# Output weights folded into the value projection of the last phase, and a rotated first phase

**Profiler page.** The page is one execution under the profiler, slowest core; times in us unless marked ns, Lnnn a source line. Parts: engine busy times, 40 slices in busy tenths (PEclk is TensorE's granted clock), DMA queues, the critical chain, the costliest instruction groups (busy, mean ns, idle before and its releaser), DMA issues.

```text
span 2614.4 us, 59113 instructions
## 1 busy us (share of the span) xinstructions
PE 2236.5 (86%) x17770; PEld 1837.9 (70%) x17770; DVE 1737.4 (66%) x4077; ACT 1539.8 (59%) x4488; POOL 1172.3 (45%) x1375
## 2 busy tenths in 40 slices
PE   4688888888888888859995899999999999999996
PEld 2576676766677666738994777777777777777774
DVE  4567766677666777643333677787777777777873
ACT  4466666656666666613332767777666666677760
POOL 3244444444444444422223555555555555555541
PEclk9789989999988999979997999999999999999996
DMA  2643434443334433327873011111111111111121
GB/s 81 180 113 113 113 113 113 113 113 110 112 110 113 108 102 103 110 82 211 230 230 91 22 30 40 28 30 38 40 40 40 36 40 30 39 40 30 29 26 41
DMA packets 326350, 221.13 MB, mean 85 GB/s; under 512 B 31328, under 2 KB 303776, under 8 KB 326304
## 3 DMA queue, kind: packets, MB, share of 16 engines
q1 hardware_dynamic: 311936, 174.14, 24.3%
q0 software_dynamic: 14368, 46.42, 6.6%
HBM read 189.80 MB, written 34.22 MB: 86 GB/s over the span
## 4 chain that ended last, share of the span: by engine, by line
PE 35%; issue 30%; POOL 18%; DVE 9%; DMA 4%; ACT 1%; SPq 1%; POOLq 1%; DVEq 0%; ACTq 0%
POOL xs L822 5%; PE PD L1776 4%; PE PM L1785 4%; PE PA L1933 3%; POOL v_sb L797 3%; DMA ws<-cw_rows 3%; PE PD L2060 3%; POOL rst L761 2%; PE PA L2074 2%; PE PD L2074 2%; PE PD L1806 2%; DVE v_sb L1209 2%; POOL er L910 2%; PE PD L1700 2%; DVE xn_F L1167 1%
## 5 line engine op out<-in xcount | busy, mean ns | idle before, releaser
L910 POOL TENSOR_TENSOR er<-er,rrc 128x480 f32<-128x480 f32 x256 | 259.2, 1018 | 411.0 <-DVE rrc L1368 411.0
L1059 ACT ACTIVATE er<-er,nmx 128x120 f32<-128x120 f32 x1024 | 389.0, 384 | 58.0 <-DVE nmx L1325 57.3
L1011 ACT ACTIVATE er<-er,zk 120x128 f32<-120x128 f32 x1024 | 307.0, 387 | 145.9 <-DMA er<-scratch 145.5
L1776 PE MATMUL PD<-pT_hid,v_sb 120*64 120x128 f32 x3840 | 275.2, 290 | 58.6 <-DVE pT_hid L1272 42.5
L1776 PEld LDWEIGHTS PD<-pT_hid,v_sb 120*64 120x64 f32 x3840 | 218.8, 143 | 90.1 <-DVE pT_hid L1272 45.8
L797 POOL TENSOR_TENSOR v_sb<-v_sb,rkh 120x1024 f32<-120x1024 f32 x64 | 119.7, 1901 | 208.5 <-DVE sel L1512 199.1
L1059 ACT ACTIVATION_READ_ACCUMULATOR er<-er,nmx 128x1 f32 x1024 | 195.1, 191 | 0.0
L1272 DVE SCALAR_TENSOR_TENSOR pT_hid<-er,PD 120x512 f32<-120x512 f32 x256 | 163.3, 683 | 43.5 <-PE PD L1796 30.5
L1785 PE MATMUL PM<-wout_sb,oT 128*128 128x128 f32 x1024 | 153.3, 299 | 41.0 <-DVE oT L1281 40.6
L1304 DVE COPY v_sb<-PD 120x512 f32<-120x512 f32 x128 | 88.3, 692 | 134.5 <-PE PD L1704 132.8
L1321 DVE TENSOR_TENSOR er<-PD,mask_sum 128x480 f32<-128x480 f32 x256 | 164.4, 642 | 18.0 <-PE PD L1807 16.1
(11 more groups left out here) (316 smaller groups left out, 6261.2 us busy)
## 6 DMA issues: line engine op xcount, KB each, us to landing
er<-scratch SPq DMA_DIRECT2D x256, 240.0 KB, 5.3
ab<-scratch SPq DMA_DIRECT2D x256, 128.0 KB
ws<-w_all POOLq DMA_DIRECT2D x74, 384.0 KB, 3.5
ws<-cw_rows SPq DMA_DIRECT2D x64, 256.0 KB, 5.0
xs_in<-xs SPq DMA_DIRECT2D x75, 128.0 KB, 3.4
ys<-ys_sb SPq DMA_DIRECT2D x74, 128.0 KB, 2.4
x_in<-x_kept SPq DMA_DIRECT2D x17, 256.0 KB, 2.6
x_in<-x SPq DMA_DIRECT2D x16, 256.0 KB, 3.1
```

The costliest lines, as they stand in the source:

```text
L910: pool.tensor_tensor(blk, blk, rrc[:, n % RING, :].unsqueeze(2).broadcast_to([128, HB, SC]), ALU.mult).then_inc(pnorm, 1)
L1011: last = nc.scalar.activation(row, row, ACT.Tanh, bias=zk[:, head:head + 1])
L1059: last = nc.scalar.activation(row, row, ACT.Exp, bias=nmx[:, n % RING, i:i + 1], scale=-1.0, accum_out=rsm[:, n % RING, i:i + 1])
L1776: last = pe.matmul(dst[64 * (i % 2):64 * (i % 2) + 64, (i // 2) * S:(i // 2 + 1) * S], v_sb[:, b, h * DH:(h + 1) * DH], pT[:, (2 * k + i % ...
```

**Starting point.**

- profiled execution, span: 2615.97 us, 2614.4 us
- TensorE busy, mean granted clock: 2236.5 us (86%), 0.927
- VectorE, ScalarE, GpSimd busy: 66%, 59%, 45%
- DMA, whole span: 221.13 MB, mean 85 GB/s
- TensorE busy per 140 us, first phase (600 to 740): 116.58 us
- TensorE busy per 140 us, last phase (1900 to 2040): 131.05 us
- TensorE's named waits in 1550 to 2500, five lines: 17.7, 17.3, 11.7, 10.2 and 7.5 us

**Computes.**

```python
# layer 0
attn = (f_q @ f_k.T) / (norm(f_q) * norm(f_k) + COS_EPS)      # per head
x = x + tanh(g) * ((attn @ f_v).reshape(n, H * DH) @ W_out + b_out)
x = x + tanh(g) * (shared(x) + sum over top 2 experts of p_e * expert_e(x))
# layer 1
V = (ctx @ Wv + bv)                                            # 16 heads of 64
w = softmax(where(causal, Q @ K.T / 8, -inf))                  # per head
x = x + tanh(g) * ((w @ V).reshape(n, H * D) @ Wo + bo)
x = x + tanh(g) * (routed(x) + shared(x))
```

**Patch.** In the last phase each head's value weights are multiplied on the chip with its output weights, once, in stage RT (16 products of 128x64 and 64x128, kept as high and low parts `wvo_hi`, `wvo_lo`). The value projection then gives 2048 columns a batch (16 tiles of 120x512 a group instead of 8), two batches at a time in the room of `v_sb`; tiles 8 to 15 are projected within their own group. Probabilities times these are summed over the 16 heads in PM, and head outputs, their copies and the output projection go. In the first phase the first four blocks of the next group (LEAD) stand ahead of the placing (P) and the storing (W), the shared expert's hidden rows ahead of the ranking, key turns wait for their own batch's values, and the counting has two matmuls instead of fourteen. In stage RT the zero stores are split over two queues. At the turn keys and values (KV) stand ahead of G, queries (QS) behind it, and one gather's indices are made earlier.

```diff
-T_LAG, AV_LAG = 6, 8
+T_LAG, AV_LAG = 6, 7
+LEAD = 4
-QK_AT = {17: (0,), 18: (1,), 19: (2,), 20: (3,), 22: (4,), 24: (5, 6, 7)}
-V_AT = {19: (0,), 20: (1,), 21: (2, 3), 23: (4,)}
+QK_AT = {18: (0,), 19: (1,), 20: (2,), 21: (3,), 22: (4,), 24: (5, 6, 7)}
+V_OWN = {11: (8, 9), 13: (10, 11), 15: (12, 13), 16: (14,)}
+V_LAST, V_LAST_AT = 15, 17
+V_AT = {19: (0,), 20: (1,), 21: (2,), 22: (3,)}
...
-    (1, [("N", 0), ("L0A", 0), ("KT", 0), ("Q", 0)]),
-    (G - 1, [("N", 1), ("L0B", 0), ("L0A", 1), ("F0K", 0), ("Q", 1), ("F0Y", 0), ("W", 0)]),
-    (1, [("L0B", G - 1), ("F0", G - 1), ("F0Y", G - 1), ("W", G - 1), ("RT", 0), ("XF", 0)]),
+    (1, [("N", 0), ("L0A", 0), ("KT", 0), ("Q", 0), ("LEAD", 0)]),
+    (G - 1, [("N", 1), ("L0B", 0), ("L0A", 1), ("F0K", 0), ("Q", 1), ("F0Y", 0), ("LEAD", 1), ("P", 0), ("W", 0)]),
+    (1, [("L0B", G - 1), ("F0", G - 1), ("F0Y", G - 1), ("P", G - 1), ("W", G - 1), ("RT", 0), ("XF", 0), ("H", 0), ("L", 0)]),
     (X_TRIPS, [("X", 0)]),
-    (1, [("XL", 0), ("H", 0), ("G", 0), ("H", 1), ("QA", 0), ("QB", 0)]),
-    (1, [("G", 1), ("H", 2), ("CF", 0)]),
-    (G - 2, [("G", 2), ("H", 3), ("C", 1)]),
+    (1, [("XL", 0), ("KV", 0), ("G", 0), ("H", 1), ("QS", 0)]),
+    (1, [("G", 1), ("L", 1), ("H", 2), ("CF", 0)]),
+    (G - 2, [("G", 2), ("L", 2), ("H", 3), ("C", 1)]),
...
+            def values_out(dst, j):
+                cols = slice(j % 4 * 512, j % 4 * 512 + 512)
+                return product(dst[0:SC, :], (cT[:, j // 4, :], cT_lo[:, j // 4, :]), (wvo_hi[:, cols], wvo_lo[:, cols]))
...
+            def weighted_values(at, n):
+                b = n // 4
...
+                for i in range(HB):
+                    h = HB * (n % 4) + i
+                    last = pe.matmul(PM[:, b * D:(b + 1) * D], pT[:, n % P_RING, i, :], vo[:, b % 2, h * D:(h + 1) * D],
+                                     start=(n % 4 == 0 and i == 0), stop=(n % 4 == 3 and i == HB - 1))
...
-                        project_out(k, wo_sb)
...
-                            attention_out(dst, k).then_inc(d_full, 1)
...
+                    if AV_LAG <= s < BLK + AV_LAG:
+                        weighted_values(at, s - AV_LAG)
...
             def v_f0(g, at):
...
-                router0(at)
+                router0(at, 0)
                 for half in range(2):
                     dve.wait_ge(a_done, at("a_done", g0_job(at, half) + 1))
                     nc.vector.tensor_tensor(hid[:, 0, half, :], bank(at, half), sg[:, half, :], ALU.mult).then_inc(d_done, 1)
+                router0(at, 1)
...
             def turn_keys(at, job, j):
+                pe.wait_ge(d_done, at.latest("L0A")("d_done", 2 * b + 2))
...
-                pe.matmul(dst[:, 0:NB * E], earlier[:], flat_sel, start=True, stop=False, skip_group_check=True)
-                for d in range(1, NB):
-                    pe.matmul(dst[:, d * E:NB * E], ones[:], flat_sel[:, 0:(NB - d) * E], start=False, stop=(d == NB - 1),
-                              skip_group_check=True)
-                for b in range(NB):
-                    last = pe.matmul(dst[:, NB * E:NB * E + E], ones[:], flat_sel[:, b * E:(b + 1) * E], start=(b == 0),
-                                     stop=(b == NB - 1), skip_group_check=True)
-                last.then_inc(d_full, 1)
+                pe.matmul(dst[:, 0:NB * E], earlier[:], flat_sel, start=True, stop=True)
+                pe.matmul(dst[:, NB * E:2 * NB * E], ones[:], flat_sel, start=True, stop=True).then_inc(d_full, 1)
```

More of the change, by code:

```diff
@@ L82, in woven_jobs @@
             d += ["CW"]
+        d += [("V", j) for j in V_OWN.get(s, ())]
+        if s == V_LAST_AT:
+            a += [("V", V_LAST)]
         if tail:
-            a += {15: ["X"], 16: ["C"]}.get(s, [])
+            a += {15: ["X"], 17: ["C"]}.get(s, [])
             for m in QK_AT.get(s, ()):
@@ L88, in woven_jobs @@
     if tail:
-        d += [("V", 5), ("V", 6), ("V", 7)] + [("S", n) for n in range(EARLY)]
+        d += [("V", j) for j in range(4, 8)] + [("S", n) for n in range(EARLY)]
     if front:
@@ L599, in load_scales, with s_lead @@
                                  rows[p].unsqueeze(0).broadcast_to([64, NB, S])).then_inc(ab_loaded[k % 2], 16)
+            def s_lead(g, at):
+                for n in range(LEAD):
+                    sp.wait_ge(d_done, at("d_done", s_job(n) + 1))
+                    load_logs(g, n + RING)
             def s_l0b(g, at):
@@ L622, in s_rt @@
                 sp.wait_ge(moved, 1 + G)
-                for e in range(E):
+                for e in range(E // 2):
                     end = sp.value_load(ends[0:1, e:e + 1], min_val=0, max_val=ROWS - XB)
@@ L876, in p_h @@
                 if at.section == TURN:
[L877 to L880, removed]
                     gather(at)
@@ L884, in p_g @@
                 if at.section == TURN:
+                    pool.wait_ge(ys_last, 32)
+                    for k in range(X_RING):
+                        pool.wait_ge(ys_stored[k], 16 + 16 * XN // X_RING)
+                    gather(At(ROUTED, len(SECTIONS[ROUTED][1]) - 2, 0))
                     for step in range(4):
@@ L1002, in log_norms, with a_lead, tanh_blocks @@
                 nc.scalar.activation(rn0[:], lg2[:], ACT.Exp, scale=-0.5).then_inc(logs, 1)
+            def a_lead(g, at):
+                act.wait_ge(nrm, at("nrm"))
+                tanh_blocks(at, range(LEAD))
             def a_l0b(g, at):
-                act.wait_ge(nrm, at("nrm"))
-                for n in range(BLK):
+                tanh_blocks(at, range(LEAD, BLK))
+            def tanh_blocks(at, blocks):
+                for n in blocks:
                     act.wait_ge(zq_loaded[n % RING], at("zq_in", 16 * (n // RING + 1)))
@@ L1104, in a_f0, with a_rt @@
                         keys(at, kt_job(at, j), j)
+            def a_rt(g, at):
+                for k in range(2):
+                    nc.scalar.activation(wvT[:, 4 * k:4 * k + 4, :], bank(at, k).rearrange("p (m i) -> p m i", m=4),
+                                         ACT.Copy).then_inc(a_done, 1)
+                for k in range(4):
+                    act.wait_ge(d_full, at("d_full", k + 1))
+                    nc.scalar.activation(wvo_hi[:, k * 512:(k + 1) * 512], PD[:, at.bank("d_done", D_BANKS, k), :],
+                                         ACT.Copy).then_inc(w_hi, 1)
+                act.wait_ge(table_ready, at("table", 17))
+                act.wait_ge(moved, 1 + G)
+                for e in range(E // 2, E):
+                    end = act.value_load(ends[0:1, e:e + 1], min_val=0, max_val=ROWS - XB)
+                    act.dma_start(xs[bass.ds(end, XB), :].rearrange("(r p) d -> p r d", r=2),
+                                  zeros[:].unsqueeze(1).broadcast_to([128, 2, D])).then_inc(padded, 16)
             def a_xf(g, at):
@@ L1264, in finish_norm, with weighted, v_lead @@
                 normalise(src, dst, (r - 3) * NB, r, 128, ready)
-            def v_l0b(g, at):
[L1267 to L1274, removed]
+            def weighted(at, s, job, n):
+                dve.wait_ge(tanh_ready, at("tanh", n + 1))
+                nc.vector.scalar_tensor_tensor(pT[:, s % P_RING, :, :].rearrange("p h q -> p (h q)"),
+                                               er[0:SC, s % RING, :], 1.0, bank(at, job)[0:SC, :],
+                                               ALU.add, ALU.mult).then_inc(d_done, 1)
+            def v_lead(g, at):
+                dve.wait_ge(scaled, 3)
+                for s in range(LEAD):
+                    weighted(at, s, s_job(s), s)
+            def v_l0b(g, at):
+                for s in range(LEAD - 1, BLK + 4):
+                    if LEAD <= s < BLK:
+                        weighted(at, s, later(s_job(s)), s - LEAD)
                     if s >= 3 and s % 2 == 1 and (s - 3) // 2 < 2 * NB:
@@ L1286, in v_l0b, with v_kv, v_qs @@
                 row_stats(at, 0, x1, 2 * NB, 128)
-            def v_qa(g, at):
-                lower_parts(at)
+            def v_kv(g, at):
+                lower_c(at, a_job(at, "C"))
                 masks(at)
-                for j in range(QM - 2):
-                    values1(at, j, v1_job(j))
+                for j in range(2 * NB):
+                    values1(at, j, d_job(at, "V", j))
+            def v_qs(g, at):
+                lower_x(at, a_job(at, "X"))
+                dve.wait_ge(mask_ready, at("mask"))
+                for n in range(EARLY):
+                    masked_scores(at, n, d_job(at, "S", n))
             def masks(at):
@@ L1412, in v_c @@
                             places(at.latest("H"))
+                    for j in V_OWN.get(s, ()):
+                        values1(at, j, d_job(at, "V", j))
                     if tail(at):
@@ L1422, in v_c @@
                 if tail(at):
-                    for j in range(5, 2 * NB):
+                    for j in range(4, 8):
                         values1(at, j, d_job(at, "V", j))
@@ L1629, in v_rt @@
                 scale_rest()
+                for k in range(4):
```

(82 more changed lines are left out.)

281 lines of the change are left out of this document (137 added, 144 removed).

**Forecast.** The prediction took TensorE to bound both attention phases, with gaps at group handovers. Its terms summed as 2618 - 80 + 48 - 17 = 2569 us, range 2525 to 2618.

**After the run.** Slower: a run takes 1.3% more time than it did.

The changed kernel takes 2653.27 us (median of 4, 2649.62 to 2658.91) against 2619.41 us for the kernel before in the same runs (median of 4, 2615.17 to 2622.23): a ratio of 1.0132, 95% interval 1.0117 to 1.0147. It is 34 us slower, where 2569 us was predicted.

The account below looks back on a forecast made before the run.

Parts of the forecast that it names:

- The step that failed: First phase, handovers between groups of four batches: attention starts about 5 us earlier, taken as 5.3 us for each of 15, -80 us.
- the largest waits of TensorE: First phase: waits for probabilities at a handover and for the feed-forward's hidden rows, which the change was to shorten.
- a pace set by the loads of attention rows from DRAM: First phase, strongest way to end slower: row loads pace blocks, leaving -25 us; with other losses 2673 us; slower had 0.11.
- The last phase: Last attention phase: more value products, partly offset by a removed wait and filled gaps; +3 us for 16 groups, +48 us.
- The price of the products: Last phase: sixteen value tiles instead of eight, three products each at 0.23 us pitch, 5.6 us more a group.
- The term of the weighted sums: Last phase: eight new matmuls take 2 x 0.99 = 1.98 us against 2.01 us before, so nothing saved on TensorE.
- The seam: Between the phases: first group's keys and values fill TensorE's idle 20 us; with split zero stores, less folding, about -17 us.

**Why the prediction was wrong.**

**The measured outcome.** The kernel became 34 us slower (2653.27 against 2619.41 us, ratio 1.0132, 1.0117 to 1.0147). The last phase makes the loss: 15 of its periods take 1074.4 us instead of 1033.7, +40.7 us. The seam between the phases returns 8.0 us, and the first phase, from which the gain was to come, takes 1001.8 us instead of 997.8. The main cause of the loss is that VectorE makes the low part of the next group's context later in each group of the last phase; with nothing but the masks moved behind it, 26 us came back. The main cause of the missing gain is that VectorE, which works in program order, meets the next group's statistics and normalisation before their inputs are there; with both moved later, 43 us came back.

**The step that failed: the first phase gains about 5 us at each of 15 handovers, 80 us in all.** The prediction took an earlier start of each group's attention for a shorter period. The start did move: VectorE's first weighting of a group begins 6.3 us earlier relative to the copy of the query norms' rows (`qrowT`). But it ran into inputs of the next group. In program order, between the blocks of attention, VectorE also takes the statistics (mean and variance) of the next group's input rows and then normalises them. The statistics need the load of those rows, which is issued behind the placing of the routed rows. The normalisation needs reciprocal roots that GpSimd makes behind the placing and eight scatters. The change put four weightings ahead of the placing, which ends 1.2 us later counted from the same copy, and VectorE reaches the statistics 2.4 us behind it instead of 7.1. It stands 4.9 us at the statistics (61.8 us in total, 14 times) and the early start is spent waiting. With the statistics alone one block pair later that wait went, the one for GpSimd's roots took its place (50.5 us in total), and the time rose to 2680.9 us. With statistics and normalisations later the kernel took 2609.9 us, and the period fell from 66.8 to 64.0 us. Whether the later normalisations alone would have done was not tried.

The kernel before gains 12 us from moving its normalisations (2605.4 us), the changed one 43 us from moving both. With that done in both, the first phase of the changed kernel is 27 to 36 us shorter, an estimate from two profiled runs. So the new order of the first phase was worth some 30 us, not 80, and only with those waits out of VectorE's way. The prediction read the largest waits of TensorE, which did shrink (38.1 to 21.7 and 36.7 to 15.1 us), and took them for the path. It named a pace set by the loads of attention rows from DRAM as the way the gain could be given back; this was not it, since the faster run has the same loads.

That a later instruction of VectorE cannot pass a waiting one is what the Trainium skill says in "PSUM — Partial Sum Buffer", section "Engine vs sequencer instructions": the queues of ScalarE, VectorE and GpSimd are strict first in, first out. The trace agrees: 4.92 us of idle VectorE stand before the statistics, and the second operation on head outputs (`oT`) behind the placing starts 8.6 us behind it; with the statistics moved later it starts 5.3 us behind it.

**The last phase: +48 us predicted, +40.7 measured, near by luck.** The prediction added up TensorE's work. The price of the products was right: three at a pitch of 0.23 us, 5.6 us more a group. The term of the weighted sums was mis-sized: "2 x 0.99 us, nothing is saved" took the pitch of the old output projection where the narrow paired matmuls follow it. Four matmuls of that shape take 0.81 us in the new order, so a pair of blocks costs 1.62 us instead of 2.01 and a group saves up to 3.1 us. Busy time of TensorE rose by 50.8 us over 15 periods, 3.4 us a group. But the products added in the front of a group, for the eight value tiles that a group projects within itself (the own tiles), are not what lengthened the phase. With two of three products taken out of these tiles (3.7 us a group) the phase took 1074.0 us, the same, and 2652.1 us in all; doubling the value products in the tail of the kernel before did cost, 4.7 us a group of 5.6.

The main cause is the order of work on VectorE in the front of each group. The phase's program runs in numbered steps, up to 24 a group. The own tiles read the context, so the next group's context is turned later, and VectorE makes its low part (what the high part of a `float32r` operand leaves over) at step 18, behind seven copies of own tiles, the causal masks and the row positions (`places`) of the next group, instead of at step 16 ahead of masks and positions. VectorE is full there, as its timeline in the changed kernel shows:

```profile
1908.49 0.68 DVE L1372 COPY v_sb<-PD 120x512 f32<-120x512 f32 x1
...
1910.62 1.48 DVE L1365 TENSOR_SCALAR mask_sum<-mask_in 128x480 f32<-128x480 int32 x1
1912.14 0.66 DVE L1367 TENSOR_TENSOR mask_sum<-mask_sum,causal 128x480 f32<-128x480 f32 x1
...
1914.38 0.65 DVE L1250 TENSOR_TENSOR cT_lo_all<-er,cT_all 128x480 fp32r<-128x480 f32 x1
```

TensorE's first key projection waits 1.9 us for it. With nothing but the masks moved from step 17 to 19 the kernel took 2627.5 us, 26 us less, and the 15 periods 1048.3 us instead of 1074.4: 64% of the last phase's loss. Half of these 26 us is the shorter wait, the other half the same matmuls at a higher granted clock (0.98 instead of 0.97 in the mean). With the own tiles' copies cut to an eighth it took 2634.1 us, 19.6 us less in those periods. What the two would give together was not measured. The last 14.6 us (1048.3 against 1033.7) stay open between the own copies, the later turn of the context and its way over ScalarE. With the masks moved and two of three products of the own tiles gone the periods took 1047.9 us, so these products do not account for them; the longer wait for VectorE (29.6 us) stands in their place, and what they would cost if VectorE were faster was not tried.

**The seam: -17 us predicted, -8.0 measured.** Keys and values of the first group do fill the gap (TensorE is busy 9.04 of 10 us where it was idle), but not all that was moved there was on the path: the stretch from 1400 to 1410 is now 2.19 us busy, since the queries still wait for the gathered rows. One wait of 28.6 us became one of 10.6 us. Why not more came back wasn't tried.

**What to carry to other kernels.**

Before a start is moved earlier, find what closes the loop's period. The largest waits of the busiest engine need not be it: here two of them shrank by 38 us together and nothing came of it. A distance that stays alike in several variants (here placing to normalisation, 17 to 20 us) points at a chain, but only a variant that moves its consumer shows whether it holds the period. An engine that takes its work in order turns any late input for the next trip into a stall for this one, so new work put ahead of a load's issue or a scatter has to come with later consumers; moving them gave 43 us. And test a suspected engine by taking work off it: two thirds of the own tiles' products were free, while the masks moved two steps were worth 26 us.

**What was not expected of the hardware.**

Small operations of VectorE take many times longer beside GpSimd's. The operation with which the masks begin takes 1.48 us at step 17, in the kernel before as in the changed one, and 0.41 us at step 19 (medians), for the same 128x480 elements. With the masks moved the stall had passed to another operation, 128x64 elements that take 0.22 us in the changed kernel: its median is 1.30 us with the masks moved alone and 1.31 us with two of three products of the own tiles gone besides. VectorE first, then GpSimd in the latter run:

```profile
1974.95 1.32 DVE L1513 TENSOR_TENSOR above<-posg,first_row 128x64 f32<-128x64 f32 x1
```

```profile
1974.71 1.48 POOL L923 TENSOR_TENSOR xo<-x,zeros 128x512 f32<-128x512 f32 x1
```

They end within 0.1 us of each other. The Trainium skill, "SBUF — State Buffer", section "SBUF: two separate sides", says that a VectorE operation in a two-port mode, or one with two inputs in SBUF beside a GpSimd operation that reads SBUF, and the GpSimd operation take a shared pair of ports as an exclusive lock: the one that starts first has it for its whole instruction. The trace agrees in these two rows: GpSimd's starts first, and the small operation, with two inputs, ends with it. So the order of work on VectorE also decides which operation is stretched; VectorE's busy time in the 15 periods stayed at 790.3 us, against 788.9.

Narrow matmuls in pairs (64 output rows each) and full ones do not change places for free. The kernel before shows it within 5 us: the same four float32 matmuls of the output projection take 0.99 us where the paired ones follow them (1553.61 to 1554.60) and 0.81 us where a full projection follows:

```profile
1557.77 1.05 PE L1785 MATMUL PM<-wo_sb,oT 128*128 128x128 f32 x8
1558.58 0.48 PE L1700 MATMUL PA<-xT,wq_hi 128*128 128x512 f32 x1
```

In the changed kernel they take 0.81 us too where value products follow. That it is the change of width that costs the 0.18 us is read from these rows; no run varied it alone.
